# Attention stage with more probability places, lent score banks and a quarter of the mask in constant rows

**Profiler page.** One profiled execution on the slowest core, in us unless ns is written; L12 is line 12 of the kernel. 1 busy time (PEld: TensorE's weight loads), 2 busy tenths in 40 slices (PEclk: granted clock), 3 DMA queues, 4 the chain that ended last, 5 costly groups with the idle time before them and its releaser, 6 DMA issues.

```text
span 684.8 us, 14480 instructions
## 1 busy us (share of the span) xinstructions
PE 642.0 (94%) x5407; PEld 484.4 (71%) x5407; DVE 497.3 (73%) x1300; ACT 493.2 (72%) x846; POOL 300.3 (44%) x461
## 2 busy tenths in 40 slices
PE   4899999999999999999999999889989899999995
PEld 2687878888887878887788877555556565666664
DVE  6767476577566686668786688998897678877455
ACT  5799688778778878877887685248666776567660
POOL 1412121232133363135383637568777653554660
PEclk9999999999999999999999999999999999999999
DMA  9200000000000011000020264414243322112001
GB/s 296 82 1 1 1 0 1 2 0 1 1 0 1 1 46 47 1 1 1 24 69 13 78 199 129 130 48 155 72 151 94 113 93 66 64 49 66 18 2 48
DMA packets 41655, 37.11 MB, mean 54 GB/s; under 512 B 2880, under 2 KB 36960, under 8 KB 41584
## 3 DMA queue, kind: packets, MB, share of 16 engines
q1 hardware_dynamic: 41584, 36.17, 16.9%
HBM read 21.21 MB, written 14.68 MB: 52 GB/s over the span
## 4 chain that ended last, share of the span: by engine, by line
PE 59%; DVE 19%; ACT 10%; issue 6%; DMA 3%; SPq 1%; POOL 1%; DVEq 1%; ACTq 0%; POOLq 0%
PE PSA L921 19%; PE PSA L925 18%; DVE MX L1315 6%; PE PSA L1123 4%; DMA QS<-dq 3%; DVE G L1187 3%; PE PSA L940 3%; PE PSA L1110 2%; ACT PSA L1361 2%; PE PSA L1075 2%; ACT G L1357 2%; PE PSA L1060 1%; ACT PB L1450 1%; DVE RA L1308 1%; PE PSA L1053 1%
## 5 line engine op out<-in xcount | busy, mean ns | idle before, releaser
L1315 DVE TENSOR_REDUCE MX<-PSA 128x6 f32<-128x768 f32 x128 | 118.7, 950 | 25.3 <-PE PSA L1082 24.9
L921 PE MATMUL PSA<-ah,WH 128*128 128x512 f32 x320 | 130.0, 406 | 0.5 <-DVE G L1187 0.5
L925 PE MATMUL PSA<-al,WH 128*128 128x512 f32 x320 | 125.2, 391 | 0.0
L1361 ACT ACTIVATE PSA<-PSA,SC 128x512 f32<-128x512 f32 x128 | 84.7, 662 | 55.0 <-PE PSA L925 54.5
L1450 ACT ACTIVATE PB<-PSA 128x768 f32<-128x768 f32 x128 | 100.7, 815 | 12.8 <-PE PSA L1110 12.5
L921 PE MATMUL PSA<-bh,WH 128*128 128x512 f32 x256 | 104.8, 410 | 2.7 <-DVE G L1187 2.3
L1533 POOL TENSOR_SCALAR_AFFINE_SELECT PB<-PB 128x512 f32<-128x512 f32 x128 | 80.5, 635 | 54.6 <-ACT PB L1450 52.6
L925 PE MATMUL PSA<-bl,WH 128*128 128x512 f32 x256 | 100.3, 392 | 0.0
L1479 POOL TENSOR_SCALAR VE<-MV 128x4 f32<-128x4 f32 x46 | 10.9, 237 | 195.3 <-DVE MV L1162 195.3
L1192 DVE TENSOR_TENSOR al<-PSA,ah 128x512 fp32r<-128x512 f32 x64 | 44.0, 688 | 52.6 <-ACT ah L1368 52.2
L921 PEld LDWEIGHTS PSA<-ah,WH 128*128 128x128 f32 x320 | 60.4, 189 | 13.1 <-issue 0.7
(11 more groups left out here) (148 smaller groups left out, 1354.3 us busy)
## 6 DMA issues: line engine op xcount, KB each, us to landing
KS<-dk SPq DMA_DIRECT2D x32, 192.0 KB
QS<-dq SPq DMA_DIRECT2D x32, 192.0 KB
dk<-CB SPq DMA_DIRECT2D x16, 192.0 KB, 2.6
dq<-CB SPq DMA_DIRECT2D x16, 192.0 KB, 2.3
X<-in_x SPq DMA_DIRECT2D x8, 256.0 KB, 6.8
dk<-CB SPq DMA_DIRECT2D x16, 128.0 KB, 2.1
dq<-CB SPq DMA_DIRECT2D x16, 128.0 KB, 1.9
VA<-in_ones SPq DMA_DIRECT2D x4, 512.0 KB
```

The source lines that it names most:

```text
L921: e.matmul(o, WH[:, col:col + 128], hi, start=first, stop=False)
L925: return e.matmul(o, WH[:, col:col + 128], low, start=False, stop=last)
L1315: e.tensor_reduce(MX[:, u % 2, 1:4, :].rearrange("p t (l g) -> p l t g", l=2)[:, :, :, g], PSA[:, b:b + 2, 0:384].rearrange("p l (t k) -> ...
L1361: e.activation(bank(b), bank(b), ACT.Gelu, scale=SC[:, k:k + 1]).then_inc(a_gelu, 1)
```

**Starting point.**

| | before |
|---|---|
| time, median of 3 runs | 686.41 us |
| span of the profiled execution | 684.8 us |
| TensorE matmul busy | 642.0 us (94%) |
| VectorE busy | 497.3 us (73%) |
| ScalarE busy | 493.2 us (72%) |
| GpSimd busy | 300.3 us (44%) |
| granted TensorE clock | full in nearly all of the span |

**Task.**

```python
x = x + 0.5 * L0_ffn(layernorm(x))        # x is (16, 256, 128) float32; silu*linear, two gelu layers of 512
x = x + L0_attn(layernorm(x))             # linear attention, no softmax
x = x + 0.5 * L0_ffn(layernorm(x))
x = x + 0.5 * L1_ffn(layernorm(x))        # two of eight experts for each sequence
x = x + L1_attn(layernorm(x))
x = x + 0.5 * L1_ffn(layernorm(x))

def L1_attn(x):                           # 16 heads of 8, causal, 256 positions
    q, k, v = heads(x @ W_Q.T), heads(x @ W_K.T), heads(x @ W_V.T)
    q, k = rope(q), rope(k)
    scores = where(causal, q @ k.T / sqrt(8), -inf)
    return (softmax(scores) @ v) @ W_O.T
```

**Patch.**

- Probability places (`SLOTS`) 4 to 8, sets of q/k/v buffers (`KEPT`) 4 to 5, lead of first over second passes (`LEAD`) 12 to 20 steps.
- Weighing is a job of its own (`weigher`, priority 5.9, ahead of second passes at 6), where it was a part of `probs`.
- Banks 4 and 5 join 6 and 7 for small steps once both feed-forward streams are over, and all eight once the last second pass is laid.
- The upper right quarter of each diagonal block of the mask comes from two constant rows of k and q (48 and 49 of each half), no longer from the first mask product, which now writes 64 columns in each block in place of 128. Products of q and k are 50 and 52 rows deep in place of 48 and 50. The constant rows are loaded once for each buffer, and `pass1` waits for them.
- `VQ` is doubled. The planner's durations and its cost of a change of tile shape on TensorE are other numbers.

```diff
-    "pass1": [("P", 0.35, 0.51), ("V", 0.868, 0.95)],
+    "pass1": [("P", 0.29, 0.46), ("V", 0.868, 0.95)],
-    "pass2": [("P", 0.18, 0.34), ("A", 0.69, 0.81), ("G", 0.59, 0.63)],
-    "weigh": [("P", 0.79, 0.86), ("A", 0.27, 0.38)],
+    "pass2": [("P", 0.17, 0.34), ("A", 0.69, 0.81), ("G", 0.59, 0.63)],
+    "weigh": [("P", 0.69, 0.78), ("A", 0.27, 0.38)],
...
-KINDS = {"up": "r", "hid": "r", "down": "r", "pass1": "h", "pass2": "h"}
+TILES = {"pass1": "h", "pass2": "h", "weigh": "q"}
-KEPT = 4
+STAY = 0.0
+WEIGH = 5.9
+KEPT = 5
+SLOTS = 8
-LEAD = 12
+LEAD = 20
...
+class Banks:
+    def __init__(self, free):
+        self.free, self.ids = free, [6, 7]
+    def get(self, order):
+        while True:
+            for i in self.ids:
+                free = self.free[i]
+                if free is not None and order.left(free) <= order.clock["P"] + AHEAD:
+                    self.free[i] = None
+                    return i, free
+            yield
...
-                self.clock["P"] += 0.08 * (kind != "h" and self.pe == "h")
+                self.clock["P"] += 0.094 * (kind != self.pe)
...
+            if m == 2:
+                self.sr.ids = [6, 7, 5, 4]
...
     def probs(self, u, mx):
         ps = []
+        self.add(WEIGH, self.weigher(u, ps), "q")
         for i in range(8):
-            if i > 3 and i % 2 == 0:
-                yield from self.until(ps[i - 3].done)
-                yield from self.weigh(u, i // 2 - 2)
-            while self.pbfree[i % 4] is None:
+            while self.pbfree[i % SLOTS] is None:
                 yield
...
-        for g in (2, 3):
+            self.sr.ids = [6, 7, 5, 4, 3, 2, 1, 0]
+
+    def weigher(self, u, ps):
+        while self.turn["weigh"] != u:
+            yield
+        for g in range(4):
+            while len(ps) < 2 * g + 2:
+                yield
             yield from self.until(ps[2 * g + 1].done)
-            yield from self.weigh(u, g)
...
+            w = self.put("weigh", u=u, g=g, b=b, emptied=free, emptied2=self.otfree[u % 2])
+            self.pbfree[2 * g % SLOTS] = self.pbfree[(2 * g + 1) % SLOTS] = [w]
...
-        PB = sb("PB", [128, 4, 3, 2, 128])
+        PB = sb("PB", [128, SLOTS, 3, 2, 128])
-        VQ = sb("VQ", [128, 2, 128])
+        VQ = sb("VQ", [128, 2, 2, 128])
...
+                    w.wait_ge(s_far[u % KEPT], 64)
...
-                            e.matmul(PSA[:, b + h, 0:384].rearrange("p (t k) -> p t k", t=3)[:, 0::2, 64 * k:128],
-                                     IM[64 * h:64 * h + 64, k, :], MK[64 * h:64 * h + 64, k, :, 64 * k:128],
+                            e.matmul(PSA[:, b + h, 0:384].rearrange("p (t k) -> p t k", t=3)[:, 0::2, 64 * k:64 * k + 64],
+                                     IM[64 * h:64 * h + 64, k, :], MK[64 * h:64 * h + 64, k, :, 64 * k:64 * k + 64],
                                      start=(k == 0), stop=False, skip_group_check=True)
...
-                        e.matmul(PSA[:, b + h, 0:128], Q[64 * h:64 * h + 48, g, 0:128], K[64 * h:64 * h + 48, g, 0:128],
+                        e.matmul(PSA[:, b + h, 0:128], Q[64 * h:64 * h + 50, g, 0:128], K[64 * h:64 * h + 50, g, 0:128],
...
-                                         K[64 * h:64 * h + 50, g, 128 * k:128 * k + 128],
-                                         Q[64 * h:64 * h + 50, g, 128 * k:256], start=(k == 0), stop=True,
+                                         K[64 * h:64 * h + 52, g, 128 * k:128 * k + 128],
+                                         Q[64 * h:64 * h + 52, g, 128 * k:256], start=(k == 0), stop=True,
...
-                    for m in range(2):
-                        e.dma_start(KS[st.i][48 + m:113 + m:64, :, :].rearrange("p g s -> p (g s)").bitcast(F32),
-                                    I["rows"][m]).then_inc(s_one[st.i], 16)
+                    for T, a, z in ((KS, 0, 4), (QS, 4, 6)):
+                        for h in range(2):
+                            e.dma_start(T[st.i][64 * h + 48:64 * h + 48 + z - a, :, :].rearrange(
+                                "p g s -> p (g s)").bitcast(F32), I["rows"][a:z, :]).then_inc(s_far[st.i], 16)
...
+    far = np.zeros((6, 4, 64), f32)
+    far[0, 1] = far[1, 3] = far[2] = 1.0
+    far[3] = -1.0
+    far[4, 0] = far[5, 2] = NEG
```

More of the change, by code:

```diff
@@ L126, in __init__ @@
         self.xtr = Ring(range(2))
-        self.sr = Ring((6, 7))
+        self.bank = [[] for _ in range(8)]
+        self.sr = Banks(self.bank)
         self.gr = Ring(range(3))
@@ L133, in __init__ @@
         self.yr = Ring(range(1))
-        self.bank = [[] for _ in range(6)]
         self.jobs = []
@@ L142, in __init__ @@
         self.first = None
-        self.turn = {"prep": 0, "reloc": 0, "peaks": 0, "probs": 0}
+        self.turn = {"prep": 0, "reloc": 0, "peaks": 0, "probs": 0, "weigh": 0}
         self.qfree = [None] * KEPT
@@ L146, in __init__ @@
         self.otfree = [[], []]
-        self.vqfree = []
+        self.vqfree = [[], []]
         self.vcfree = [[], []]
         self.hmfree = []
-        self.pbfree = [[], [], [], []]
+        self.pbfree = [[] for _ in range(SLOTS)]
         self.outs = [0] * NC
@@ L184, in put @@
             if eng == "P":
-                kind = KINDS.get(name, "f")
-                self.clock["P"] += 0.08 * (kind != "h" and self.pe == "h")
+                kind = TILES.get(name, "f")
+                self.clock["P"] += 0.094 * (kind != self.pe)
                 self.pe = kind
@@ L204, in fill @@
     def fill(self, t):
-        free = {b: f for b, f in [*enumerate(self.bank), *self.sr.free.items()] if f}
+        free = {b: f for b, f in enumerate(self.bank) if f}
         if not free or not self.opened:
@@ L224, in left, with add @@
                     for s in steps or []] + [0.0])
-    def add(self, prio, job):
-        self.jobs.append((prio, len(self.steps), job))
+    def add(self, prio, job, tiles="f"):
+        self.jobs.append((prio, len(self.steps), job, tiles))
     def run(self):
@@ L231, in run @@
             n = len(self.steps)
-            self.jobs.sort(key=lambda j: (j[0]() if callable(j[0]) else j[0], j[1]))
+            self.jobs.sort(key=lambda j: ((j[0]() if callable(j[0]) else j[0]) - STAY * (j[3] == self.pe), j[1]))
             for j in list(self.jobs):
@@ L531, in attend @@
         self.turn["reloc"] += 1
-        self.add(self.lead, self.peaks(u, rl))
+        self.add(self.lead, self.peaks(u, rl), "h")
         while self.vfree[u % KEPT] is None:
@@ L562, in maxima @@
         yield from self.until(mx.done)
-        self.add(6, self.probs(u, mx))
+        self.add(6, self.probs(u, mx), "h")
     def probs(self, u, mx):
@@ L576, in probs @@
             p2 = self.put("pass2", u=u, g=i, b=k, src=mx, emptied=self.bank[k] + self.bank[k + 1],
-                          emptied2=self.pbfree[i % 4])
-            self.pbfree[i % 4] = None
+                          emptied2=self.pbfree[i % SLOTS])
+            self.pbfree[i % SLOTS] = None
             self.bank[k] = self.bank[k + 1] = [p2]
@@ L585, in probs @@
         if u == NB - 1:
-            for b in range(6):
-                self.sr.ids.append(b)
-                self.sr.free[b] = self.bank[b]
-        for g in (2, 3):
-            yield from self.until(ps[2 * g + 1].done)
-            yield from self.weigh(u, g)
[L593 to L604, removed]
+            self.sr.ids = [6, 7, 5, 4, 3, 2, 1, 0]
[5 more added lines that the diff above has]
+                yield
+            yield from self.until(ps[2 * g + 1].done)
+            while self.otfree[u % 2] is None:
+                yield
+            b, free = yield from self.sr.get(self)
+            w = self.put("weigh", u=u, g=g, b=b, emptied=free, emptied2=self.otfree[u % 2])
+            self.otfree[u % 2] = [] if g < 3 else None
+            self.sr.free[b] = [w]
+            self.pbfree[2 * g % SLOTS] = self.pbfree[(2 * g + 1) % SLOTS] = [w]
+        self.turn["weigh"] += 1
+        self.vfree[u % KEPT] = [w]
+        self.add(6.6, self.fin(u, w))
     def fin(self, u, w):
         yield from self.until(w.done)
-        while self.vqfree is None:
+        while self.vqfree[u % 2] is None:
             yield
-        out, vqfree, self.vqfree = [], self.vqfree, None
+        out, vqfree, self.vqfree[u % 2] = [], self.vqfree[u % 2], None
         for h in range(2):
@@ L621, in fin @@
         on = self.put("flat", u=u, b=b, emptied=free, emptied2=self.vcfree[u % 2], src=o)
-        self.vqfree = self.sr.free[b] = [on]
+        self.vqfree[u % 2] = self.sr.free[b] = [on]
         self.vcfree[u % 2] = None
@@ L788, in build @@
         s_one = [sem(f"s_one{u}") for u in range(KEPT)]
+        s_far = [sem(f"s_far{u}") for u in range(KEPT)]
         s_qs = [sem(f"s_qs{u}") for u in range(KEPT)]
@@ L1074, in tensor @@
                         for h in range(2):
-                            e.matmul(PSA[:, b + h, 0:384].rearrange("p (t k) -> p t k", t=3)[:, 0::2, 64 * k:128],
```

(31 more changed lines are left out.)

**Estimate beforehand.** The prediction took TensorE to set the pace behind about 420 us. From 686.4 us it took 7.8 us for the narrower mask and 9 us of slack, giving 669.6, rounded to 670 us, range 657 to 683.

**Effect.** New time over old: 0.9718, so faster.

The changed kernel takes 667.96 us, the median of five runs (667.05 to 668.24), beside 687.04 us for the kernel before (686.03 to 688.26) on the same chip. The ratio is 0.9718, 95% interval 0.9704 to 0.9731: 19.1 us faster. The profiled execution has a span of 666.3 us, 18.5 us under the 684.8 us of before.

The account below looks back on a forecast made before the run.

Parts of the forecast that it names:

- The mask term: First passes, nearly all behind 420 us: masking 128 columns instead of 256 with the first product saves about 7.8 us over 128 passes.
- The slack term: TensorE behind 420 us: looser limits win a quarter, 9 us, of about 35 us of slack ahead of the last 25 us.
- the last 25 us: The end of the kernel: a serial chain that the change does not shorten.
- The way to the other side: Lent banks starve score pairs, VectorE's reductions start late: 0.15 us lost on each of 128 first passes, 692 us; slower 0.12.

**Why the time was right and the split of it wrong.**

The forecast was 670 us against 667.96 us measured. The two terms behind it were each off, in opposite directions: some 6 us too much for the narrower mask product, some 8 us too little for the looser planner. That the sum came out is luck; the direction was reasoned, the split was not right.

**What made the kernel faster.** The main cause is the set of four planner limits that decide how far the attention units may overlap: a fifth q/k/v buffer, two score banks lent to small steps, a lead of 20 steps of first over second passes, and eight probability places. With those four as before, and everything else of the change kept, the kernel took 686.74 us, ratio 0.9995 to the kernel before: the whole gain of 19 us was gone. In another order of steps, made by moving one planner estimate by 0.01 us, the kernels with the new and with the old limits differed by 20.1 us.

**The mask term, 7.8 us forecast, about 2 us measured.** The forecast took the busy time of the 256-column mask products less that of the 128-column ones and let all of it reach the end, since TensorE "sets the pace" at 54 to 56 busy us of 60. This is the step that failed. With the wide product put back in the same order the kernel took 669.78 us in place of 667.96, and the narrow mask alone took the kernel before from 686.49 to 684.67 us. TensorE did get its time back: the next product starts 0.05 us sooner in each first pass, 6 to 7 us in all. Of that about 2 us reached the end, and over 2 us turned into idle time (13.9 us from 420 to 660 us with the narrow product, 11.5 us with the wide one). The rest went into slack that the busy column does not show. A group of four narrow mask products is recorded as 0.29 us long where the next group starts 0.12 us after it, and the union of such overlapping records fills short gaps. The Trainium skill, Perfetto Trace Analysis, section Tensor Engine Instruction, says that a TensorE end time is estimated by the profiler and not observed; the overlap of the records in this trace agrees. From the last score products of a first pass to a second pass behind them, for one, it is 0.152 us in the mean of 50 places with the narrow product and 0.133 us with the wide one. Nor was TensorE alone on the chain of waits of the kernel before: from 420 us on VectorE's score reductions had 15.0% of it and the reloads of q and k 7.0%.

**The slack term, 9 us forecast, some 17 us measured (the gain of 19 less the 2 of the mask).** The forecast added the filler products and the idle time of TensorE behind 420 us, called some 35 us of it slack ahead of the last 25 us, and took a quarter. The trace gives nearer 40: 53 us of filler and idle time in all, less 14 in the last 25. It put most of the slack down to score evictions, late reloads and the tail, though TensorE's waits for the first two come to 9.1 us. The direction was right, the size half of what came, and the quarter had no measurement behind it. The wait for reloads was the misleading figure. TensorE waited for them for 2.6 us only, because it had second passes and weighing to do meanwhile. The chain of waits of the kernel before had three reloads with 19.55 us of transfer; after the change it had none. With four buffers put back alone the kernel took 676.31 us (0.9841), and five reloads stood on its chain. The 32.6 us that they fill there cost 8.5 us: a chain shows which resource ties the ends together, but its share is not the gain. That another chain lies close below it is the likely reason, and not shown.

**The limits do not add up.** Taken back one at a time they cost 15.2 us (banks), 10.1 us (lead), 8.5 us (buffer) and 3 to 4 us (places, the difference of two runs), some 37 us in all, where all four together cost 19.0 us. An order change alone moves the time by 6 to 7 us, so the single figures are rough. That each of the first three brings back a brake that eats about half of the gain or more is the likelier reading, not a shown one. The brakes look different in the traces: without the buffer it is the reload; with the short lead the chain runs through the exponentials (11.4% against 4.1%) and VectorE's reductions wait 22.0 us for scores against 15.1; without the lent banks ScalarE waits 38.5 us for weighing products against 22.2 (in an execution that was 4.8 us longer than that kernel's median).

**The way to the other side.** The forecast feared that lent banks starve the score pairs, by 0.15 us on each of 128 first passes, and that the kernel ends at 692 us. Not lending them cost 15.2 us. VectorE's waits for scores fell from 24.9 us before to 15.1 us with the change, and were 24.7 us with everything changed but the lending.

**The last 25 us** were said to stay. The last weighing product starts 21.8 us before the end in the kernel before (663.0 of 684.8) and 18.7 us in the changed one (647.6 of 666.3): 3 us shorter, little of the gain.

**Left open.** What the weighing job, the doubled `VQ` and the new planner durations are worth alone was not tried; with the old limits they brought nothing. Nor was the kernel before tried with the four new limits alone, so the limits may need the weighing job to bring their gain. Which single limit matters most cannot be told within the luck of the order.

**What to carry to other kernels.**

When an engine is shown 90% busy by modelled ends, price a saving by the distance of successive starts, and then ask what else would have to move before it reaches the end: here 7.8 us by busy time was 6 to 7 us by starts, and gave 2 at the end. Look for transfers on the chain of waits, not in the wait list of the busiest engine; a short wait can hide a long round trip, from buffer release over reload to first use. In a kernel whose order comes from a planner, test a limit in two different orders before believing its figure, as a hundredth of a microsecond in one estimate moved this one by 6 to 7 us.

**What the runs showed of the hardware.**

Leaving the 64-row tile shape on TensorE costs about 0.09 us. In the changed kernel four products of the second pass (rows of 64) are followed by first-pass products of the same shape after 0.18 us and by weighing (columns of 32) after 0.27 us:

```profile
560.50 0.34 PE L1129 MATMUL PSA<-QS,KS 52*128 52x256 bf16 x4
560.68 0.28 PE L1095 MATMUL PSA<-MK,IM 64*128 64x128 bf16 x4
...
562.52 0.34 PE L1129 MATMUL PSA<-QS,KS 52*128 52x256 bf16 x4
562.79 0.86 PE L1142 MATMUL PSA<-PB,VA 128*32 128x256 f32 x16
```

The Trainium skill, TensorEngine Tiling (Array Packing), section Key Properties, says that changing the tiling mode drains TensorE; a later start of 0.09 us fits that.

The medians from 420 to 660 us say the same. In the kernel before it is 0.18 us to a first pass (39 places) and 0.27 us to weighing (19 places). In the changed kernel, from the last score products of a first pass, it is 0.11 us to a second pass (50 places) and 0.20 us to filler products, which are bf16 as well but use the full array (16 places), so the data type is not what costs.

A reload of 48 rows of q and k for each half, four transfers of 192 KB, cost the queue's engine 0.7 to 0.8 us of issue each. On the chain the last landed 6.4 to 6.6 us after its issue in the kernel before, and up to 7.3 us in the changed kernel with four probability places and four q/k/v buffers. From the first issue to the first product that uses the buffer it is thus about 9 us (522.97 to 531.97 us in the kernel before), as long as some nine reductions of VectorE at 0.95 us.
